# Seven block products in place of eight for every dense product of a fused attention and FFN layer

## The diff under test

Every dense product is now computed as a 2x2 block product: the inner dimension, the weight rows and the 1,024 rows of the chunk are each cut in half, and seven products of half size are done where the plain form does eight. One unit covers 256 output columns and the 1,024 rows: seven products of 8 (or 7) matmuls each. The five differences of weight blocks are made by VectorE in every unit (`diffs`), and the seven combinations of the activations once per chunk (`sums`, `attn_sum`, the `act7` additions). Three products are copied out of PSUM in mid unit (`s3`, `s4`, `s1`) and added up on VectorE, while further products go on in the same banks. ScalarE subtracts the zero point 128 of two weight blocks per unit (`center`), which drops the column sum and its correction. The output product runs first after the attention and is stored to a DRAM buffer `scr`. The FFN runs in three groups of 8, 7 and 7 pairs of hidden blocks: gate and up units of a group, then its down units over that group alone. The results of groups 0 and 1 are added to `scr` by transfers with `accum_op`; those of group 2 read `scr` back, are transposed and added to x. Down weights are loaded once per chunk, where they were loaded once per row tile.

```diff
+X1A, X2B, DAB, S1, SA, SB, S2 = range(7)
+
+D1, D7, D2, D5, D6 = range(5)
...
+    for c in range(NCH):
+        for mat in range(3):
+            for pr in range(8):
+                un = unit("qkv", c, 8)
+                un.mat, un.pr = mat, pr
+        for op in range(8):
+            un = unit("wo", c, 8)
+            un.op = op
+        for g in range(3):
+            for j in range(GP[g]):
+                for kind in ("gate", "up"):
+                    un = unit(kind, c, 8)
+                    un.g, un.j, un.ct = g, j, ct
+                    ct += 1
+            for op in range(8):
+                un = unit("fz" if g == 2 else "fa", c, GP[g])
+                un.g, un.op, un.ct = g, op, ct
+                ct += 1
+    return units
...
+    scr = nc.dram_tensor("scr", [NCH, 8, 128, 2048], F32).ap()
...
+    X7 = at("X7", [128, 7 * 4096], BF16, 0)
...
+    act7 = at("act7", [128, 7 * 4096], BF16, 56 * KB)
...
+    BA = [p0[:], pb4[:].bitcast(F32)]
+    BB = [p1[:], pb5[:].bitcast(F32)]
+    BC = [p2[:], pb6[:].bitcast(F32)]
+    BF = [p3[:], pb7[:].bitcast(F32)]
...
+        def load_last(un):
+            k = un.op % 2
+            n = un.i // 2
+
+            e.wait_ge(s_acc[0], 16 * 8 * (un.c + 1))
+            e.wait_ge(s_acc[1], 16 * 8 * (un.c + 1))
+            if un.op >= 2:
+                e.wait_ge(v_f, 4 * (un.i - 1))
+            e.dma_start(ST[k][:], scr[un.c, un.op]).then_inc(s_scr[k], 16)
+            if un.op >= 2:
+                e.wait_ge(s_y[k], 32 * n)
+            else:
+                e.wait_ge(p_prod, 7 * (un.c * PER + FZ0))
+            rows = dx[un.c * CH:(un.c + 1) * CH, :].rearrange("(h p) cc -> p h cc", p=128)
+            e.dma_start(XR[k][:].rearrange("p (h cc) -> p h cc", h=8),
+                        rows[:, :, un.op * 256:(un.op + 1) * 256]).then_inc(s_res[k], 16)
...
+            else:
+                e.wait_ge(v_df, 2 * (u - 2) + 2)
+                e.wait_ge(a_ct, UNITS[u - 2].ct + 1)
+            if un.kind == "gate":
+                src = dwg[GOFF[un.g] + un.j]
+            elif un.kind == "up":
+                src = dwu[GOFF[un.g] + un.j]
+            else:
+                src = dwd[un.op][:, GOFF[un.g] * 512:(GOFF[un.g] + un.nj) * 512]
+            e.dma_start(RAW["ef"][u % 2][:, 0:un.nj * 512], src).then_inc(s_r8[u % 2], 16)
+
+        def add_partial(un):
+            k = un.op % 2
+            e.wait_ge(a_f, 4 * un.i + 4)
+            if un.g == 0 and un.op == 0:
+                e.wait_ge(s_do[0], 16 * 4 * (un.c + 1))
+                e.wait_ge(s_do[1], 16 * 4 * (un.c + 1))
+            if un.g == 1 and un.op == 0:
+                e.wait_ge(s_acc[0], 16 * (8 * un.c + 4))
+                e.wait_ge(s_acc[1], 16 * (8 * un.c + 4))
+            e.dma_start(scr[un.c, un.op], ST[k][:], accum_op=ALU.add).then_inc(s_acc[k], 16)
...
+            for k in range(EF0, PER):
+                if k + 2 < PER:
+                    load_raw(UNITS[base + k + 2])
+                if UNITS[base + k].kind == "fa":
+                    add_partial(UNITS[base + k])
...
+        def product(un, bank, weights, k, name, first, last):
+            for j in range(un.nj):
+                ins = e.matmul(bank[un.u % 2], weights(un, k, j), operand(un, name, j),
+                               start=(first and j == 0), stop=(j == un.nj - 1), skip_group_check=True)
+            ins.then_inc(p_prod, 1)
...
+            if un.kind in ("fa", "fz") and un.op == 0:
+                e.wait_ge(v_as, 3 * (22 * un.c + GOFF[un.g] + GP[un.g]))
+            if w is not None:
+                wait_b(w)
+            if un.ct >= 0:
+                e.wait_ge(a_ct, un.ct + 1)
+                product(un, BB, centered, 0, SB, True, True)
+                if w is not None:
+                    wait_c(w)
+                product(un, BC, centered, 1, SA, True, True)
+            else:
+                e.wait_ge(s_raw[s], 16 * loads(un))
+                product(un, BB, block, 0, SB, True, True)
+                if w is not None:
+                    wait_c(w)
+                product(un, BC, block, 3, SA, True, True)
+            if w is not None:
+                e.wait_ge(v_c, 6 * w.u + 5)
+                if w.kind == "fz":
+                    e.wait_ge(v_y, 2 * w.i + 1)
+            e.wait_ge(v_df, 2 * u + 1)
+            product(un, BA, diff, D1, DAB, True, True)
+            e.wait_ge(a_sn, 3 * u + 1)
+            e.wait_ge(v_df, 2 * u + 2)
+            product(un, BB, diff, D5, X2B, False, True)
+            if un.kind == "fz" and un.op > 0:
+                transposes(UNITS[u - 1])
+            e.wait_ge(a_sn, 3 * u + 2)
+            product(un, BC, diff, D2, X1A, False, True)
+            e.wait_ge(a_sn, 3 * u + 3)
+            product(un, BA, diff, D7, S2, False, True)
+            if w is not None:
+                e.wait_ge(v_c, 6 * w.u + 6)
+                if w.kind == "fz":
+                    e.wait_ge(v_y, 2 * w.i + 2)
+            product(un, BF, diff, D6, S1, True, True)
...
-            for tb in range(2):
-                e.wait_ge(v_act, 88 * (c + 1))
-                if tb == 0:
-                    e.wait_ge(a_gu, 176 * (c + 1))
-                else:
-                    e.wait_ge(v_lo, 2 * c + tb)
-                for k in range(HCN):
-                    ins = e.matmul(p0[0:1, 0:512], ones_c[:], actT[:, k * 1024 + tb * 512:k * 1024 + tb * 512 + 512],
-                                   start=(k == 0), stop=(k == HCN - 1))
-                ins.then_inc(p_cs, 1)
...
+        def diffs(un):
+            u, n = un.u, un.nj * 128
+            raw, df = RAW[stage(un)][u % 2], DF[stage(un)][u % 2]
+            if un.ct >= 0:
+                e.wait_ge(s_r8[u % 2], 16 * loads(un))
+            else:
+                e.wait_ge(s_raw[u % 2], 16 * loads(un))
+            if u >= 2:
+                e.wait_ge(p_prod, 7 * (u - 2) + 7)
+            if u - un.c * PER == EF0 + 1:
+
+                e.wait_ge(v_c, 6 * (u - 1))
+            e.tensor_tensor(view(df, 0, [[n, 3], [1, n]]), view(raw, 0, [[n, 3], [1, n]]),
+                            view(raw, 3 * n, [[0, 3], [1, n]]), ALU.subtract).then_inc(v_df, 1)
+            e.tensor_tensor(view(df, 3 * n, [[n, 2], [1, n]]), view(raw, n, [[n, 2], [1, n]]),
+                            view(raw, 0, [[0, 2], [1, n]]), ALU.subtract).then_inc(v_df, 1)
+
+        def unit(un):
+            u, s, i = un.u, un.u % 2, un.i
+            k = u - un.c * PER
+            s3, s4, s1 = SNAP[stage(un)]
+            if k not in (WO0 - 1, PER - 1):
+                diffs(UNITS[u + 1])
+            e.wait_ge(a_sn, 3 * u + 2)
+            e.tensor_tensor(s4[:], s3[:], s4[:], ALU.add).then_inc(v_c, 1)
+            e.wait_ge(a_sn, 3 * u + 3)
+            e.wait_ge(v_c, 6 * u + 1)
+            e.tensor_tensor(s1[:], s4[:], s1[:], ALU.add).then_inc(v_c, 1)
...
+            e.wait_ge(p_prod, 7 * u + 4)
+            e.wait_ge(v_c, 6 * u + 2)
+            e.tensor_tensor(s4[:], s4[:], BB[s], ALU.subtract).then_inc(v_c, 1)
...
+            if un.kind == "up":
+                e.wait_ge(a_g, 4 * i + 4)
+                if un.j == 0 and un.g == 0:
+                    e.wait_ge(s_do[0], 16 * 4 * (un.c + 1))
+                if i > 0:
+                    e.wait_ge(v_as, 3 * i)
+                e.scalar_tensor_tensor(TMP[:, 0:512], BB[s], suT[:, h0:h0 + 1], G[:, 0:512],
+                                       ALU.mult, ALU.mult).then_inc(v_a, 1)
...
+                e.wait_ge(v_a, 4 * i + 4)
+                o = un.j * 512
+                tmp = view(TMP, 0, [[512, 2], [1, 512]])
+                e.tensor_tensor(view(act7, S1 * 4096 + o, [[4096, 2], [1, 512]]), tmp,
+                                view(act7, X1A * 4096 + o, [[0, 2], [1, 512]]), ALU.add).then_inc(v_as, 1)
+                e.tensor_tensor(view(act7, SB * 4096 + o, [[4096, 2], [1, 512]]), tmp,
+                                view(act7, X2B * 4096 + o, [[0, 2], [1, 512]]), ALU.add).then_inc(v_as, 1)
+                e.tensor_tensor(act(DAB, un.j), act(X1A, un.j), act(X2B, un.j), ALU.subtract).then_inc(v_as, 1)
...
+        def add_rows(un):
+            s, k = un.u % 2, un.op % 2
+            e.wait_ge(s_res[k], 16 * (un.i // 2 + 1))
+            e.wait_ge(p_tp, 2 * un.i + 1)
...
+            def sums(i):
+                col = TILES[i] % 4 * 128
+                e.wait_ge(a_xnt, 8 * c + i + 1)
+                e.wait_ge(v_xnt, 8 * c + i + 1)
+                tx = view(TX, col, [[4096, 2], [512, 8], [1, 128]])
+                e.tensor_tensor(view(X7, S1 * 4096 + col, [[4096, 2], [512, 8], [1, 128]]), tx,
+                                view(X7, X1A * 4096 + col, [[0, 2], [512, 8], [1, 128]]), ALU.add).then_inc(v_xs, 1)
+                e.tensor_tensor(view(X7, SB * 4096 + col, [[4096, 2], [512, 8], [1, 128]]), tx,
+                                view(X7, X2B * 4096 + col, [[0, 2], [512, 8], [1, 128]]), ALU.add).then_inc(v_xs, 1)
+                e.tensor_tensor(view(X7, DAB * 4096 + col, [[512, 8], [1, 128]]),
```

(241 more changed lines are left out.)

646 lines of the change are left out of this document (314 added, 332 removed).

## What the kernel has to compute

```python
xn = layernorm(x)                                   # x: 16384 x 2048
q, k, v = xn @ Wq.T, xn @ Wk.T, xn @ Wv.T           # each weight 2048 x 2048
q, k = apply_rope(q), apply_rope(k)
q = q.reshape(B, S, 4, 4, 128).transpose(0, 1, 3, 2, 4).reshape(B, S, 16, 128)
s = einsum('bshd,bstd->bsht', q, k) / sqrt(128)     # 16 x 16 among the heads of one row
attn = einsum('bsht,bstd->bshd', softmax(s), v)
gate = silu(xn @ ((wq_gate - 128) * s_gate).T)      # 5632 x 2048, integers 0..255
up   = xn @ ((wq_up - 128) * s_up).T
y = x + attn @ Wo.T + (gate * up) @ ((wq_down - 128) * s_down).T
```

## The kernel as it stood

| | |
|---|---|
| Time, median of 3 runs | 3131.27 us (3128.96 to 3153.26) |
| The profiled execution | 3130.99 us, span 3129.4 us on its slowest core |
| TensorE (PE) busy | 2973.3 us (95%) |
| VectorE (DVE) / ScalarE (ACT) busy | 459.4 us (15%) / 493.3 us (16%) |
| Dense products: matmuls of 128x512, busy | 12,544 in 2747.1 us (of these the output product L473: 1,024 in 236.7 us) |
| Column sums L436 | 176 matmuls |
| Eviction with a scale on ScalarE, 512 columns (L697) | 688 ns |
| TensorE busy in 1610 to 1940 us (q, k, v) | 324.85 of 330 us |
| TensorE busy in 2020 to 2640 us (gate, up) | 615.38 of 620 us |
| TensorE busy in 1560 to 1610 us (start of chunk 1) | 10.8 of 50 us |
| Longest wait of TensorE on a weight transfer (L483) | 6.1 us, 11.7 us in all |

### One profiled run, no edit

How to read it: one execution, slowest core, us unless ns; L and a number is a source line. 1 busy time by engine, 2 the same in 40 slices (tenths; PEclk the granted TensorE clock), 3 DMA queues, 4 the chain that set the end, 5 groups by cost and what they waited for, 6 DMA issues and landing times.

```text
span 3129.4 us, 36471 instructions; the slowest of 8 cores (3120.7 to 3129.4 us)
## 1 busy us (share of the span) xinstructions
PE 2973.3 (95%) x14327; PEld 1389.3 (44%) x14327; DVE 459.4 (15%) x1021; ACT 493.3 (16%) x749; POOL 159.6 (5%) x306
## 2 busy tenths in 40 slices
PE   4999999999999999999849999999999999999998
PEld 2444464444444434444424444644444444344443
DVE  3001061000000011111131101710000000111111
ACT  3000072211211200000040000721221221000000
POOL 0000000000000001001000000000000000010010
PEclk9999958999999999999969999599999999999999
DMA  5222201122122144474552221012122122444644
GB/s 136 81 73 76 81 15 54 68 81 81 68 81 81 68 156 150 151 231 148 179 141 69 80 81 68 15 54 81 69 80 81 68 80 79 155 149 152 230 149 164
DMA packets 50084, 321.27 MB, mean 103 GB/s; under 512 B 5817, under 2 KB 5872, under 8 KB 22272
## 3 DMA queue, kind: packets, MB, share of 16 engines
q0 software_dynamic: 42816, 268.59, 24.3%
q1 hardware_dynamic: 4672, 33.56, 3.5%
q10 hardware_dynamic: 2432, 16.78, 2.0%
HBM read 209.85 MB, written 16.78 MB: 72 GB/s over the span
## 4 chain that ended last, share of the span: by engine, by line
PE 93%; DMA 2%; ACT 2%; issue 1%; DVE 1%; ACTq 0%; DVEq 0%; POOL 0%; POOLq 0%; SPq 0%
PE p L423 39%; PE p L349 21%; PE p L483 19%; PE p L473 7%; PE p L436 1%; PE pb L362 1%; DMA dwst<-wd 1%; PE p L374 1%; PE p L392 1%; PE pb L398 1%; ACT xn_b L634 1%; DMA xbuf<-x 1%; PE p L390 1%; PE pb L459 0%; DMA scl_stage<-sd 0%
## 5 line engine op out<-in xcount | busy, mean ns | idle before, releaser
L423 PE MATMUL p<-xnT,wst 128*128 128x512 bf16 x5632 | 1220.3, 380 | 1.7 <-ACT attnT L665 1.7
L423 PEld LDWEIGHTS p<-xnT,wst 128*128 128x128 bf16 x5632 | 552.0, 98 | 669.6 <-issue 8.0
L349 PE MATMUL p<-xnT,wst 128*128 128x512 bf16 x3072 | 665.9, 380 | 0.0
L483 PE MATMUL p<-actT,dwst 128*128 128x512 bf16 x2816 | 624.2, 381 | 11.7 <-DMA dwst<-wd 11.7
L349 PEld LDWEIGHTS p<-xnT,wst 128*128 128x128 bf16 x3072 | 301.3, 98 | 363.9 <-issue 3.3
L483 PEld LDWEIGHTS p<-actT,dwst 128*128 128x128 bf16 x2816 | 276.6, 98 | 349.4 <-issue 21.4
L569 DVE TENSOR_TENSOR actT<-gate_b,up_b 128x512 bf16<-128x512 bf16 x176 | 74.9, 425 | 1154.3 <-ACT up_b L697 1154.3
L473 PE MATMUL p<-attnT,wst 128*128 128x512 bf16 x1024 | 236.7, 385 | 0.0
L697 ACT ACTIVATE up_b<-p,suT 128x512 bf16<-128x512 f32 x176 | 121.1, 688 | 483.5 <-PE p L423 483.5
L697 ACT ACTIVATE gate_b<-p,sgT 128x512 bf16<-128x512 f32 x176 | 121.1, 688 | 481.6 <-PE p L423 481.6
L473 PEld LDWEIGHTS p<-attnT,wst 128*128 128x128 bf16 x1024 | 98.8, 99 | 111.8 <-issue 8.3
(11 more groups left out here) (71 smaller groups left out, 897.8 us busy)
## 6 DMA issues: line engine op xcount, KB each, us to landing
wst<-wgu POOLq DMA_DIRECT2D x88, 1024.0 KB, 5.1
dwst<-wd POOLq DMA_DIRECT2D x128, 704.0 KB, 4.1
wst<-wo POOLq DMA_DIRECT2D x32, 1024.0 KB, 6.6
wst<-wq POOLq DMA_DIRECT2D x16, 1024.0 KB, 6.1
wst<-wk POOLq DMA_DIRECT2D x16, 1024.0 KB, 6.0
wst<-wv POOLq DMA_DIRECT2D x16, 1024.0 KB, 5.8
out_nat<-x SPq DMA_DIRECT2D x4, 4096.0 KB, 18.8
y<-out_nat SPq DMA_DIRECT2D x8, 1024.0 KB, 10.6
```

The lines of the kernel that those rows point to most:

```text
L349: ins = e.matmul(bank[:], WST[n % 2][:, b * 2048 + kc * 128:b * 2048 + (kc + 1) * 128], xnT[:, kc * 1024 + tb * 512:kc * 1024 + tb * 512 + ...
L423: ins = e.matmul(bank[:], WST[n % 2][:, 2048 * w + kc * 128:2048 * w + (kc + 1) * 128], xnT[:, kc * 1024 + tb * 512:kc * 1024 + tb * 512 + ...
L483: ins = e.matmul(PBF[2 + b][:], DWST[hc // 22][:, cb:cb + 128], actT[:, hc * 1024 + tb * 512:hc * 1024 + tb * 512 + 512], start=(hc == 0), ...
```

## Expected

TensorE, busy 95% of the span, was taken to bound the kernel; savings gave about 2722 us if it stays fed, plus 35 + 25 + 45, about 2827 us. Predicted 2825 us, range 2755 to 2940.

## On the chip

The kernel now needs 8.7% less time.

The changed kernel takes 2860.62 us (median, 2858.01 to 2869.91), where the kernel before took 3131.09 us beside it: a ratio of 0.9127, 95% interval 0.9081 to 0.9173, or 270 us less.

A forecast was written before the change was run, and what follows sets the result against it.

The forecast's parts named there:

- The rival: Eighth product in every unit: VectorE, busy 66% of the span, sets the pace; product fits TensorE's waits, under 2960 us; no chance given.
- Matmuls: Dense products: 10,976 of 12,544 matmuls are left, which at the same rate saves 343 us.
- Column sums and their correction: Column sums go, about 40 us that VectorE waited for, and some 14 us of waits around the correction.
- Waits in the output and down products, mostly on down weights: Waits on down weights: most of their 12 us goes.
- Starts of the chunks and the attention: sums and differences of activations, uncovered: Sums ahead of q, k, v and of the output product, covered by nothing, add some 25 us.
- Down units of the last group: VectorE's 12 us against TensorE's 10.6, and scratch read back late: about 35 us in all.
- Accumulating transfers: 32 transfers of 1 MB, 7 us each, make the weight load about 2 us late per unit: 30 to 60 us.
- VectorE's weight differences: Per unit, differences of 5,120 bf16 elements on VectorE: about 3 us, scaled from 425 ns for 512.
- a way to end slower than before: Accumulations of some 20 us: 32 down units each wait about 15 us, near 3260 us; slower by over 1%: 0.025.

## Afterwards

### Why the prediction was right in the sum, and in which terms it was off

The prediction was 2825 us, in a range of 2755 to 2940; measured were 2860.6 us, 270 us less than before. The main cause is plain: seven products in place of eight take 1,568 of 12,544 matmuls from TensorE, which sets the pace before and after. With one matmul in eight left out of the kernel before, and nothing else changed, the time fell by 333 us. With an eighth product put into every unit of the changed kernel it rose by 314 us, and a gate or up unit went from 12.09 to 13.81 us. The rival, that VectorE at 66% busy paces the units, falls by the second of these: with VectorE's work unchanged, the unit grew by the whole 1.73 us of the added product.

That the total came so near is in part luck: the cost at the starts of the chunks and at the end of the attention was forecast about 41 us too low, that of the accumulating transfers about 41 us too high.

| Term | Predicted, us | Found, us |
|---|---|---|
| Matmuls | -343 | -333 |
| Column sums and their correction | -54 | -55 (27.3 per chunk) |
| Waits in the output and down products, mostly on down weights | -12 | about -25 |
| Starts of the chunks and the attention: sums and differences of activations, uncovered | +25 | about +66 |
| Down units of the last group | +35 | about +42 |
| Accumulating transfers | 30 to 60 | about +4, averaged over the cores |
| Start of a gate/up or down group | not named | about +32 |

The terms found add up to -269 us; the spans differ by 273. Most of what is missing lies in the first row: with the matmuls left out, the kernel before waited 4.7 us longer for down weights, while TensorE in the changed kernel hardly waits for weights.

**The matmuls.** Right. In the q, k, v stage TensorE was busy 332 of 332.1 us before and 292.05 of 292.2 after. It gave back nearly every matmul taken from it, since the helpers kept up. The forecast for VectorE's weight differences, about 3 us a unit scaled from 425 ns for 512 elements, came out at 2.9; but straight proportion gives 4.25 us for 5,120 elements, so the forecast took part of the 425 ns as fixed per operation without saying so. It was right in that: the 3,072 and 2,048 elements of a full unit took 1.75 and 1.22 us.

**The down weights.** Undersized. The output and down stage before took 434.0 us, while its 1,920 matmuls at 215.9 ns and 31 x 0.22 us of transposes need 421.3. Of the 12.7 us between them TensorE waited 5.4 us for weights and 1.0 us for an eviction. Some 3.5 us went to slow matmuls behind the two waits for weights (22 in 6.61 us and 44 in 11.13, against 4.76 and 9.50), and 2.7 us to the first output block, which ran behind the correction's wait (16 matmuls in 6.16 us against 3.45).

**The sums of the activations.** Here the forecast failed most. It counted only what stands after the last row tile and the last attention batch, 25 us in all. But at the start of a chunk VectorE does the statistics of the rows, and the sums stand in its order ahead of the statistics of the next tile: its busy time there went from 28.81 to 44.35 us, and the start from 63.9 to 80.2 us. Making the sums twice lengthened this start by another 12.2 us, about their own time.

In chunk 1 the start went from 65.5 to 93.5 us. Of these 28 us, 24 lie after the first rows of x have landed: from there to the first unit it took 42 us before and 66 after. VectorE has 12.6 us of sums and 2.9 us of weight differences in that stretch, and before three of the four sets of sums it stands idle, 9.8 us in all, until ScalarE has copied the transposed rows. The first load of x is also issued later, 8 us after the last transposes began where it was 2 us, because stores and two weight loads (3.7 us to issue) stand ahead of it on SyncE's queue. The idle time and the late load were read from the traces and not tried by themselves.

The attention grew by 11.7 us in chunk 0 and 10.1 in chunk 1; five half sums and a set of weight differences sit between its last batches on VectorE, and five more behind it, for which TensorE waits 7.0 us. 16.3 + 28.0 + 11.7 + 10.1 makes 66 us.

**The last group's down units.** The forecast gave two reasons for 35 us: 12 us of VectorE's work against 10.6 of TensorE's, and scratch read back late. The second was right, and the size nearly: 112.0 us for eight units that need 90.9, about 42 us in both chunks. The first was not: VectorE was busy 11.05 us a unit, and TensorE with its transposes 11.5. Issuing the read of the scratch ahead of the store saved 15 us; then the chain ran through the store of the result and the load of x, which share two buffers.

**The accumulating transfers.** Wrong as a cost. The prediction took 7 us for one and let the weight load behind it come 2 us late in each of 32 units, 30 to 60 us in all. They took 8.7 us and the load behind them 7.6, more than was assumed, and still turning them into plain stores saved only 4 us, averaged over the cores, and moved the ratio of the slowest core from 0.9127 to 0.9121. The prediction put the whole lateness of a load on TensorE, though the weights are prepared one unit ahead of their use, which leaves slack (this is argued from the order of the program, not measured). The worst eight units, in the second group of chunk 0, took 91.7 us with accumulation and 86.0 without.

**What was not in the sum.** A down product needs the activations of the whole group, so at each of six group changes TensorE waits for the last up unit's sums, 23.2 us in all, and the first unit after it runs long. The first such change:

```profile
768.15 14.83 PE p L500 x56
782.98 12.09 PE pb L500 x56
```

That is the granted clock. TensorE stood idle from 764.35 to 768.15 us; the granted clock reads 0.50 from 768 to 772 us, 0.65 in the next 2 us and 1.00 from 774 us on, that is 1.2 and then again 2.4 GHz, and the unit lost 2.74 us by it. The Trainium skill, TensorE: Matmul & The Clock Gate, section "What's actually happening", describes a gate with these two levels, 1.2 GHz after idling and 2.4 GHz after activity; the trace agrees. With 2.74 and 1.67 us for the first units of the first two groups in each chunk, and the waits, this makes 32 us.

The misses were +41, +32, +10 and +7 us one way and about -41, -13 and -1 us the other, which is why the total was 36 us off and not 90. The prediction also named a way to end slower than before, an accumulation of some 20 us that every down unit waits for; one took 8.7 us.

### What to carry to other kernels

Where one engine has no gap in a stage and the others are mostly idle (15 and 16% busy here), trading its work for theirs pays at nearly the full rate of the work removed, here 200 to 212 of 216 ns per matmul. How far that goes was not tried: the busiest helper here, VectorE, had some 6 us left in each pair of gate and up units. Look for the cost of such a trade outside the steady stage: at the starts and ends, where the new helper work stands in line before what everything waits for, and at each new barrier that makes the main engine idle and lose its clock. When buffers are reused through a queue, issue a transfer in the order in which its own buffer comes free, and follow the chain again after the fix: here the next transfers on the same buffers were right behind. Where single runs of the slowest core scatter by more than the effect, compare the average over the cores as well.

### What the runs showed of the hardware

An accumulating transfer of 1 MB of float32 into DRAM landed in 8.7 us (median of 32), a plain store of the same tile in the same place of the program in 5.0 us; the weight load queued behind took 7.6 and 6.6 us. VectorE at 75% busy (595.4 to 764.3 us) took nothing from TensorE: a unit of 56 matmuls took 12.09 us there, 215.9 ns each, as in the kernel before (44 in 9.50 us), where VectorE was at 15%. A pause of 3.8 us in TensorE's stream cost 2.74 us more in the 56 matmuls behind it.
